# A decoder layer in one kernel: the set-up of a long convolution split otherwise over GpSimd, ScalarE and VectorE

**Trace summary.** The page is one execution under the profiler, slowest core; times in us unless marked ns, Lnnn a source line. Parts: engine busy times, 40 slices in busy tenths (PEclk is TensorE's granted clock), DMA queues, the critical chain, the costliest instruction groups (busy, mean ns, idle before and its releaser), DMA issues.

```text
span 811.8 us, 8479 instructions
## 1 busy us (share of the span) xinstructions
PE 524.3 (65%) x2610; PEld 389.7 (48%) x2610; DVE 652.2 (80%) x1963; ACT 397.4 (49%) x630; POOL 194.6 (24%) x125
## 2 busy tenths in 40 slices
PE   3146064463656488567677687986887955687396
PEld 2125043352445365323435366763666744576286
DVE  3989999999999987969897989878989698473312
ACT  1415403363152143547764859747588485761152
POOL 0349303910810100004050231302313023110100
PEclk9667576686788789855859898998799986899789
DMA  8000000000000240000001000010000000000000
GB/s 251 33 0 1 0 0 0 1 0 0 1 0 1 72 173 1 0 1 1 2 4 29 0 2 0 1 39 1 0 2 0 2 8 0 1 1 2 6 1 6
DMA packets 6749, 13.07 MB, mean 16 GB/s; under 512 B 2237, under 2 KB 5418, under 8 KB 6314
## 3 DMA queue, kind: packets, MB, share of 16 engines
q1 hardware_dynamic: 6698, 12.48, 4.9%
HBM read 11.81 MB, written 0.52 MB: 15 GB/s over the span
## 4 chain that ended last, share of the span: by engine, by line
DVE 48%; PE 24%; ACT 12%; issue 11%; POOL 2%; DMA 1%; SPq 1%; DVEq 0%; POOLq 0%; ACTq 0%
DVE cand L1279 6%; PE M L993 5%; PE TT L982 5%; DVE big L1094 5%; DVE big L1355 5%; DVE big L1100 4%; DVE big L1087 4%; DVE mixed L1044 3%; DVE shared L1074 3%; PE M L905 2%; PE S L831 2%; ACT big L586 2%; ACT att L616 2%; DVE cand L1294 2%; DVE top L1298 2%
## 5 line engine op out<-in xcount | busy, mean ns | idle before, releaser
L831 PE MATMUL S<-ctxT,QT 97*128 97x512 f32 (+1 forms) x256 | 119.2, 618 | 43.4 <-ACT big L586 32.1
L1279 DVE MAX8 cand<-big 128x8 f32<-128x57 f32 (+1 forms) x896 | 126.6, 204 | 1.2 <-ACT big L586 1.2
L831 PEld LDWEIGHTS S<-ctxT,QT 97*128 97x128 f32 x256 | 55.8, 228 | 108.3 <-issue 65.0
L754 PE MATMUL S<-early,sel 96*128 96x256 bf16 x128 | 26.6, 349 | 112.0 <-DVEq L1102 74.5
L1094 DVE TENSOR_TENSOR_SCAN big<-big 128x1024 f32<-128x1024 f32 x32 | 87.7, 2782 | 3.8 <-ACT big L521 1.6
L377 POOL TENSOR_SCALAR rstd<-mv 128x2 f32<-128x2 f32 x28 | 6.3, 226 | 347.3 <-DVE mv L1034 347.3
L521 ACT ACTIVATE big<-big,a_neg 128x255 f32<-128x255 f32 x128 | 52.1, 494 | 67.0 <-DVEq L1076 67.0
L764 PE MATMUL M<-big,ident 128*128 128x256 f32 x256 | 78.4, 475 | 3.1 <-DVE big L1100 3.1
L982 PE MATMUL TT<-x2T,moe_w 128*128 128x256 f32 x256 | 70.3, 424 | 11.0 <-ACT shared L652 10.7
L754 PEld LDWEIGHTS S<-early,sel 96*128 96x128 bf16 x128 | 12.9, 116 | 123.1 <-DVEq L1102 79.5
L764 PEld LDWEIGHTS M<-big,ident 128*128 128x128 f32 x256 | 63.0, 252 | 16.5 <-issue 4.1
(11 more groups left out here) (260 smaller groups left out, 1026.0 us busy)
## 6 DMA issues: line engine op xcount, KB each, us to landing
moe_w<-in_moe_w SPq DMA_DIRECT2D x2, 2048.0 KB
ctxT<-in_ctxT SPq DMA_DIRECT2D x4, 600.4 KB
wts<-in_wts SPq DMA_DIRECT2D x1, 1444.0 KB, 7.3
dft<-in_dft SPq DMA_DIRECT2D x1, 768.0 KB, 11.0
rows<-in_rows SPq DMA_DIRECT2D x1, 644.5 KB, 10.4
xs_<-in_x SPq DMA_DIRECT2D x1, 512.0 KB, 4.4
V<-in_conv SPq DMA_DIRECT2D x1, 512.0 KB, 8.2
idft<-in_idft SPq DMA_DIRECT2D x1, 512.0 KB, 12.4
```

The lines of the kernel that those rows point to most:

```text
L831: mm(S[:, 512 * q:512 * q + w], QT[:, k, r * P:(r + 1) * P], ctxT[:, b % 2, 512 * q:512 * q + w], start=True, stop=True).then_inc(s_ps, 1)
L1279: link(nc.vector.max(cand[:, g % 2, q, :], s[:, t % 2, k, q * SEG:end]), q == NSEG - 1)
```

**Starting point.**

| what | value |
|---|---|
| median of 3 runs | 813.64 us (813.51 to 818.52) |
| span of the profiled execution | 811.8 us |
| VectorE (DVE) busy | 652.2 us, 80% |
| PE busy | 524.3 us, 65% |
| ScalarE (ACT) busy | 397.4 us, 49% |
| GpSimd (POOL) busy | 194.6 us, 24% |
| chain that ended last, by engine | DVE 48%, PE 24%, ACT 12%, issue 11%, POOL 2% |
| VectorE's subtract and multiply of 128x128 (L1044), first row 53.05 us | a pair took 7.31 us |
| scans, one unit's pair | 4.47 us in most units, 8.83, 10.32 and 10.39 us in three |
| VectorE's tensor_scalar 128x128 (L1148), 128x512 (L1072) | 0.23 us, 0.43 us |
| VectorE's L1188, at 83.50 us | 3.77 us |

**Task.**

```python
# selective scan, 256 inner channels, 16 states, 4 batches
A_bar = jnp.exp(dt_t[:, :, None] * A[None])
h = A_bar * h + (dt_t * x_t)[:, :, None] * B_t[:, None, :]
y_t = jnp.einsum('bdn,bn->bd', h, C_t)
...
# S4D, 128 channels, 64 complex states, L = 256
dtA = dt[:, None] * A
dC = C * (jnp.exp(dtA) - 1.0) / A
powers = jnp.exp(dtA[:, :, None] * jnp.arange(L))
K = 2.0 * jnp.einsum('dn,dnl->dl', dC, powers).real
Kf = jnp.fft.rfft(K, n=2 * L, axis=-1)
```

**Patch.** The exponents are no longer formed on GpSimd: ScalarE takes `exp(scale * are)` once per power, 32 activations of 128x128, before the decays. The rounding to whole turns goes to VectorE, two passes ahead of the first unit. GpSimd no longer adds the quarter and half turns; ScalarE gets the cosine from `sin(pi/2 - 2 pi |x|)`, with `Abs` passes. GpSimd's remaining passes are cut in quarters of 128x512, and most groups of two or four quarters wait until the scans of a named unit (`gap(gu, ...)`) are done. The sines are taken in batch 0, before they were in batch 1.

```diff
+            turn = sv[0]
+            def quarters(out, in0, in1, op):
+                for q in range(4):
+                    yield lambda q=q: pool.tensor_tensor(out[:, 4 * q:4 * q + 4, :], in0[:, 4 * q:4 * q + 4, :],
+                                                         in1[:, 4 * q:4 * q + 4, :], op)
+            def powers(lo):
+                i, ph = (0, w_ph) if lo else (1, u_ph)
+                for q in range(4):
+                    ls = slice(4 * q, 4 * q + 4)
+                    ins = pool.tensor_tensor(ph[:, ls, :], turn.unsqueeze(1).to_broadcast([P, 4, D]),
+                                             steps[:, i, ls].unsqueeze(2).to_broadcast([P, 4, D]), ALU.mult)
+                ins.then_inc(s4_arg, 1)
+            def gap(gu, quarters_, n):
+                pool.wait_ge(scan_done, CH * (gu + 1))
+                for q in range(n):
+                    last_one = next(quarters_)()
+                link(last_one)
             pool.wait_ge(s4_small, 1)
-            link(pool.tensor_tensor(w_exp, bc(are), st(0), ALU.mult))
-            link(pool.tensor_tensor(w_ph, bc(turn), st(0), ALU.mult))
-            pool.sem_inc(s4_arg, 1)
+            powers(True)
+            powers(False)
+            pool.wait_ge(s4_round, 2)
+            w_less = quarters(w_ph, w_ph, w_rnd, ALU.subtract)
+            u_less = quarters(u_ph, u_ph, u_ph2, ALU.subtract)
+            next(w_less)()
+            link(next(w_less)())
+            gap(0, w_less, 2)
             layernorm(0)
-            link(pool.tensor_tensor(u_exp, bc(are), st(1), ALU.mult))
-            link(pool.tensor_tensor(u_ph, bc(turn), st(1), ALU.mult))
-            pool.sem_inc(s4_arg, 1)
-            link(pool.tensor_scalar(u_ph2, u_ph, 0.5, None, ALU.add))
-            link(pool.tensor_scalar(u_ph, u_ph, 0.25, None, ALU.add))
-            less_whole(u_ph)
-            link(pool.tensor_scalar(w_ph, w_ph, phase[:, 0:1], None, ALU.add))
+            gap(1, u_less, 4)
+            pool.sem_inc(s4_th_in, 1)
+            pool.wait_ge(s4_fun, 5)
+            pool.wait_ge(s4_gain, 1)
+            w_all = quarters(w_ph, w_exp, w_ph, ALU.mult)
+            u_cos = quarters(u_ph, u_ph, gain(sv[10]), ALU.mult)
+            u_sin = quarters(u_ph2, u_ph2, gain(sv[11]), ALU.mult)
+            u_sum = quarters(u_ph, u_ph, u_ph2, ALU.add)
+            u_all = quarters(u_ph, u_ph, u_exp, ALU.mult)
+            gap(4, w_all, 2)
             layernorm(1)
             layernorm(0)
-            less_whole(u_ph2)
-            less_whole(w_ph)
-            pool.sem_inc(s4_th_in, 2)
-            pool.wait_ge(s4_fun, 5)
-            pool.wait_ge(s4_gain, 1)
-            link(pool.tensor_tensor(w_ph, w_exp, w_ph, ALU.mult))
+            gap(5, w_all, 2)
+            gap(5, u_cos, 2)
+            gap(6, u_cos, 2)
+            gap(6, u_sin, 2)
+            gap(7, u_sin, 2)
+            gap(8, u_sum, 2)
             layernorm(1)
             layernorm(0)
-            link(pool.tensor_tensor(u_ph, u_ph, bc(sv[10]), ALU.mult))
-            link(pool.tensor_tensor(u_ph2, u_ph2, bc(sv[11]), ALU.mult))
-            link(pool.tensor_tensor(u_ph, u_ph, u_ph2, ALU.add))
-            link(pool.tensor_tensor(u_ph, u_ph, u_exp, ALU.mult))
+            gap(9, u_sum, 2)
+            gap(9, u_all, 2)
+            gap(10, u_all, 2)
             pool.sem_inc(s4_mats, 1)
...
             A(sel[:, :], sel_c[:, :], ACT.Copy).then_inc(params_ready, 1)
+            act.wait_ge(s4_small, 1)
+            for i, powers_ in ((1, w_exp), (L16, u_exp)):
+                for l in range(L16):
+                    ins = A(powers_[:, l, :], sv[1], ACT.Exp, scale=float(i * l))
+                ins.then_inc(s4_fun, 1)
             act.wait_ge(consts_set, 1)
...
                 decays(b, 3)
                 if b == 0:
-                    act.wait_ge(s4_arg, 2)
-                    A(w_exp, w_exp, ACT.Exp).then_inc(s4_fun, 1)
-                    A(u_exp, u_exp, ACT.Exp).then_inc(s4_fun, 1)
-                if b == 1:
-                    act.wait_ge(s4_th_in, 2)
-                    A(w_ph, w_ph, ACT.Sin, scale=TWO_PI).then_inc(s4_fun, 1)
-                    A(u_ph, u_ph, ACT.Sin, scale=TWO_PI).then_inc(s4_fun, 1)
-                    A(u_ph2, u_ph2, ACT.Sin, scale=TWO_PI).then_inc(s4_fun, 1)
+                    act.wait_ge(s4_th_in, 1)
+                    A(u_ph2, u_ph, ACT.Sin, scale=-TWO_PI).then_inc(s4_fun, 1)
+                    link(A(u_ph, u_ph, ACT.Abs))
+                    A(u_ph, u_ph, ACT.Sin, scale=-TWO_PI, bias=phase[:, 0:1]).then_inc(s4_fun, 1)
+                    link(A(w_ph[0:64], w_ph[0:64], ACT.Abs))
+                    A(w_ph, w_ph, ACT.Sin, scale=-TWO_PI, bias=phase[:, 1:2]).then_inc(s4_fun, 1)
...
             bc_parts(0)
+            for i, (ph, whole) in enumerate(((w_ph, w_rnd), (u_ph, u_ph2))):
+                dve.wait_ge(s4_arg, i + 1)
+                TS(whole, ph, MAGIC, MAGIC, ALU.add, ALU.subtract).then_inc(s4_round, 1)
             for b in range(B):
                 unit(b, 0)
```

More of the change, by code:

```diff
@@ L246, in build @@
         s4_small = sem("s4_small"); s4_sin_in = sem("s4_sin_in"); s4_sin = sem("s4_sin"); s4_th_in = sem("s4_th_in")
-        s4_gain = sem("s4_gain"); s4_arg = sem("s4_arg"); s4_fun = sem("s4_fun"); s4_mats = sem("s4_mats")
+        s4_gain = sem("s4_gain"); s4_arg = sem("s4_arg"); s4_round = sem("s4_round"); s4_fun = sem("s4_fun"); s4_mats = sem("s4_mats")
         k16_ps = sem("k16_ps"); k16_sb = sem("k16_sb"); kT_ready = sem("kT_ready"); kf_ps = sem("kf_ps")
@@ L378, in layernorm @@
                 pool.tensor_tensor(rstd[:, k, :], rstd[:, k, :], half[:, :], ALU.pow).then_inc(rstd_ready, 1)
-            def less_whole(ph):
-                link(pool.tensor_scalar(w_rnd, ph, MAGIC, MAGIC, ALU.add, ALU.subtract))
-                link(pool.tensor_tensor(ph, ph, w_rnd, ALU.subtract))
             link(pool.memset(half[:, :], -0.5))
             layernorm(0)
-            link(pool.memset(phase[0:64, 0:1], 0.25))
-            link(pool.memset(phase[64:128, 0:1], 0.5))
-            link(pool.tensor_copy(phase[:, 1:2], phase[:, 0:1]))
+            link(pool.memset(phase[:, 0:1], float(np.pi / 2)))
@@ L390, in _ @@
+            link(pool.memset(phase[0:64, 1:2], float(np.pi / 2)))
+            link(pool.memset(phase[64:128, 1:2], 0.0))
             link(pool.memset(abar[:, :, :, :, 0:1].rearrange("p u c n t -> p (u c n) t"), 0.0))
             pool.sem_inc(consts_set, 1)
-            pool.wait_ge(s4_small, 1)
-            turn, are = sv[0], sv[1]
-            bc = lambda v: v.unsqueeze(1).to_broadcast([P, L16, D])
-            st = lambda i: steps[:, i, :].unsqueeze(2).to_broadcast([P, L16, D])
-            link(pool.tensor_tensor(w_exp, bc(are), st(0), ALU.mult))
@@ new lines, in gap @@
+            def gap(gu, quarters_, n):
[3 more added lines that the diff above has]
+                link(last_one)
+            gain = lambda v: v.unsqueeze(1).to_broadcast([P, L16, D])
+            pool.wait_ge(s4_small, 1)
+            powers(True)
[3 more added lines that the diff above has]
+            u_less = quarters(u_ph, u_ph, u_ph2, ALU.subtract)
```

**Outcome.** New time over old: 0.9376, so faster.

The kernel after takes 766.09 us (median of 4 runs, 763.98 to 767.17). Run beside it on the same chip, the kernel before took 816.08 us; the ratio is 0.9376, with a 95% interval from 0.9338 to 0.9413. The kernel before itself spreads from 813.5 to 819.9 us over these runs, so the ratio is the surer number.

The account below looks back on a forecast made before the run. VectorE sets the pace between 20 and 250 us and waits for GpSimd's passes; 56 us freed, about 9 us added or given back, so 813.6 - 47 = 766.6 us. Predicted 767 us, range 759 to 778.

Parts of the forecast that it names:

- VectorE's long instructions: VectorE between 20 and 250 us: normalises (23.7 us) and scans (69.8 us) far longer than their work, read as waiting for GpSimd.
- 56 us of waits: Sum freed: 21.9 us in normalises, 16 in scans, 11 in gains, 3 in softplus, up to 4 at the start.
- the 2 us for the powers at the start: Start of the kernel: GpSimd's quarters of the powers still meet it, giving back 2 us.
- the 2 us in the casts: VectorE's casts: four quarters meet the gains and the casts after units 1 and 6, 2 us each.
- the two rounding passes: Added on VectorE: about 1.2 us each, of which 1.2 us fall into an idle wait for PE, leaving 1.3 us.
- The gains: VectorE instructions L1184, L1186, L1188: 11 us freed together; 2 us given back where four quarters meet them.
- A quarter: One of GpSimd's cut passes: about 1.1 us each; two fit under the multiplies after a scan (2.33 us).
- ScalarE's 32 exponentials: Small exponentials on ScalarE, 0.2 us apart, said to end before the decays need them.
- each under the passes: Gains L1184, L1186 and L1188 said to lie under GpSimd's passes, freeing 4.3, 3.3 and 3.5 us.
- PE's convolution for the next batch comes to light: PE's convolution shows once the scan beside it is short, adding 1 us in each of two batches.
- nothing behind 270 us changes: The kernel after 270 us: claimed to stay as it was, with no change.

**Why the prediction was right, and the steps of it that were wrong.**

The forecast was 767 us with a range of 759 to 778; measured were 766.09 us. The mechanism was right. That the total came so close is in part luck, as told below.

**The main cause, right.** The time of the kernel fell because VectorE, which sets the pace of the scan stage, no longer waits for long passes of GpSimd. The forecast read VectorE's long instructions as such waits, for passes over 128x2048 tiles. Before, six normalise instructions took 23.7 us for 1.8 us of work and 24 scans 69.8 us for 53.8; after, they take 1.8 and 53.8. With the passes left out of the old kernel and VectorE's work as it was, it fell from 816.85 to 758.72 us (ratio 0.929): 58 us is what the passes cost. The change gets 50 us of them.

Three things bring it, one by one. The new split alone, with whole passes that run when they can, took 789.55 us: GpSimd's passes for the convolution add up to 92 us in the timeline before and to 40 us in that run's, since the rounding went to VectorE, at 1.2 us a pass, and the shifts and exponents to ScalarE, off the path. Cutting them into quarters brought 777.80 us: a blocked pair of normalises waits 2.50 us, not 9.09. Holding the quarters back until a unit's scans are done brought 766.09 us: they then run under multiplies that read PSUM. With the same quarters started beside the scans the kernel took 776.28 us, and each scan pair concerned 5.5 or 6.6 us for 4.47. The placing is worth about 11 us by itself.

The Trainium skill, "SBUF — State Buffer", section "SBUF: two separate sides", calls the port pair of VectorE and GpSimd "an exclusive lock, not a bandwidth split", taken by a VectorE instruction in a mode with two ports or with two inputs in SBUF, and held for a whole instruction by whoever starts first. The traces agree on who waits: a SCALAR_TENSOR_TENSOR of 0.29 us took 3.64 under a pass, while multiplies with one input in PSUM took 2.35 us under a pass and without one. That the wait lasts for the whole pass holds for GpSimd's tensor_tensor here, and not for every tensor_scalar; there the measurement decides, and it is told further down. The runs show the wait itself and no port.

**The sizes of the sum.** The forecast was that 56 us of waits come free; by the starts of the units in the two traces, leaving the passes out of the old kernel freed 56.4 us up to the last unit. Of what was given back, the 2 us for the powers at the start came to 1.9 and the 2 us in the casts to 1.8; the two rounding passes, forecast at 1.3 us net, cost 1.2. The gains were forecast to wait 2 us and waited 1.0: of their instructions under the quarters only one was long (1.24 us for 0.29). A quarter was put at 1.1 us and took 1.25. The sum of these is 50.5 us (56.4 less 5.9), and the scan stage gained 50.3. ScalarE's 32 exponentials ended at 34.2 us, ahead of the decays at 36.5, as forecast.

**Wrong in a detail: "each under the passes".** The three long gains were read as lying under two GpSimd passes, and as ending about when those end. Two of them do. The third, a TENSOR_TENSOR of 128x128, lies under a later pass, a tensor_scalar from 83.42 to 88.86 us, and ended at 87.27, 1.6 us ahead of it. Its 3.5 us came free all the same.

**Wrong: "PE's convolution for the next batch comes to light", 1 us in each of two batches.** The multiplies behind the short scans started after 0.22 us of idle time in both batches, no more than at other units. The convolution's matmuls themselves became shorter, 3.70 us in both batches in place of 5.48 and 5.75, at a granted clock of 1.00 in place of 0.67 and 0.64. The clock alone does not explain it: in the first of the two, PE was done with what the next multiplies need 2.1 us before they started, so a convolution of the old length would have left them 0.3 us (an estimate from these rows).

**Wrong: "nothing behind 270 us changes".** The scan stage gained 50.3 us, 3 us more than the whole forecast, and 2.7 us of it were lost in the attention. There, 26 matmuls took 5.82 us in place of 3.17, at a mean granted clock of 0.52 in place of 1.00, and all that followed moved by 2.7 us. The other runs fit: in all four other changed kernels where these matmuls took 5.7 to 5.8 us, the lead over the kernel before dropped by 2.6 to 3.0 us around them; in the kernel with quarters that wait for no scans they took 3.17 us, as before, and the lead stayed at 38.7 us to the end. What moved the clock stays open.

**The luck in the number.** The two misses have opposite signs: in the traces the kernel gained 3 us more than forecast up to its last unit and lost 2.7 us behind it, 47.5 us in all for a forecast of 47. And the forecast started from 813.6 us for the kernel before, which came to 816.1 when it was run beside the kernel after; by these medians the gain is 50.0 us, and the forecast of 47 was 3 us short.

**What to carry to other kernels.**

When short VectorE instructions show the length of a GpSimd pass and end when it ends, GpSimd's passes are on the critical path, however small its share of it on the page (POOL 2% here). Take passes off GpSimd first, then cut them so that a collision costs little, and then start them where VectorE reads PSUM for as long as they last; taken in this order, the three were worth about 27, 12 and 12 us here. Count the window: two quarters (2.50 us) about fit under one pair of multiplies (2.33 us), four only under two pairs.

**What the runs showed of the hardware that was not expected.**

**The waiting goes both ways.** With the quarters beside the scans, a group of two took 6.48 us in place of 2.50. Who came first decided what a scan pair cost: 6.6 us in the three units where the trace has GpSimd first, by 0.01 us, and 5.5 us in the six where the first scan starts ahead of the group.

**GpSimd's tensor_scalar lets a VectorE instruction with two inputs in before it ends.** In the kernel before, a scan of 2.3 us that met a tensor_tensor pass ended 2.1 us behind it (228.90 against 226.76 us), so it ran when the pass was over. Under a tensor_scalar pass of one operation, a scan ended only 0.4 us behind it (71.84 against 71.42). Timeline of both engines in the kernel before:

```profile
65.94 5.48 POOL L407 TENSOR_SCALAR moe_w<-moe_w 128x2048 f32<-128x2048 f32 x1
66.19 5.65 DVE L1094 TENSOR_TENSOR_SCAN big<-big 128x1024 f32<-128x1024 f32 x1
...
83.42 5.44 POOL L409 TENSOR_SCALAR att<-att,phase 128x2048 f32<-128x2048 f32 x1
83.50 3.77 DVE L1188 TENSOR_TENSOR att<-att 128x128 f32<-128x128 f32 x1
...
220.39 6.37 POOL L424 TENSOR_TENSOR moe_w<-moe_w 128x2048 f32<-128x2048 f32 x1
222.38 6.52 DVE L1094 TENSOR_TENSOR_SCAN big<-big 128x1024 f32<-128x1024 f32 x1
```

L1188 shows it most plainly: it ended 1.6 us before its pass did, and five short instructions behind it ran inside the rest of that pass at their usual 0.28 to 0.29 us. Counted back from its end by its usual length, it began 1.9 us before the end of the pass, and so did the scan above and the one before it (63.00 to 66.26 us, under the pass that ended at 65.86); this is an estimate from the rows. A VectorE tensor_scalar did wait to the end: the one that began at 74.22 us took 4.57 us and ended at 78.79, when its pass, a tensor_scalar of two operations, did (78.72). Why the two differ was not tried; GpSimd's spans in a profile are rough, too.

**A VectorE instruction with a single input also waits.** The normalise is a tensor_scalar with one tensor. The Trainium skill, "VectorE: DVE Perf Modes", section "Mode 2×_2P — use both read ports for one tensor", says that fp32 instructions of this kind read through both ports. The traces fit: 128x512 took 0.43 us as a tensor_scalar and 0.69 us as a tensor_tensor, and the same tensor_scalar took 3.46 us under a pass. Not every instruction with a single input waits: a RECIPROCAL of 128x128 at 78.83 us took the same 0.95 us under a pass as without one.

**A gain of 50 us early came with another granted clock 185 us behind it**, and with 2.7 us lost. No step of the work there had changed. In five of the six changed kernels these 26 matmuls met the lower clock, in one they did not, and no run shows what decides it.
